# The query product of a filtered-attention block: 16-bit parts with a scale made on the chip, in place of rounded 32-bit parts

**Trace summary.** How to read it: one execution, slowest core, us unless ns; L and a number is a source line. 1 busy time by engine, 2 the same in 40 slices (tenths; PEclk the granted TensorE clock), 3 DMA queues, 4 the chain that set the end, 5 groups by cost and what they waited for, 6 DMA issues and landing times.

```text
span 945.2 us, 14241 instructions
## 1 busy us (share of the span) xinstructions
PE 839.8 (89%) x5042; PEld 560.4 (59%) x5042; DVE 698.8 (74%) x1577; ACT 607.3 (64%) x926; POOL 271.3 (29%) x294
## 2 busy tenths in 40 slices
PE   5564769999999997999999999999999999999374
PEld 4454638888999985555555555555555555554163
DVE  5997858998899982577777776777777777755453
ACT  5887946643444552687776876877867768766133
POOL 3335046640665562011221211111222211111300
PEclk9986969999999998999999999999999999999766
DMA  6459965500232115223033051230240521000199
GB/s 191 135 174 229 238 169 197 184 5 6 104 126 73 67 58 160 55 87 102 1 96 93 17 159 43 88 105 4 88 114 27 148 60 43 7 1 21 60 381 359
DMA packets 58543, 101.04 MB, mean 107 GB/s; under 512 B 6422, under 2 KB 37194, under 8 KB 58344
## 3 DMA queue, kind: packets, MB, share of 16 engines
q1 hardware_dynamic: 38936, 50.91, 18.3%
q0 software_dynamic: 13664, 38.93, 14.2%
q10 hardware_dynamic: 5872, 10.29, 2.8%
HBM read 51.76 MB, written 53.47 MB: 111 GB/s over the span
## 4 chain that ended last, share of the span: by engine, by line
PE 75%; DVE 6%; DMA 5%; issue 3%; ACT 2%; POOL 1%; ACTq 0%; POOLq 0%; SPq 0%; DVEq 0%
PE banks L1379 25%; PE banks L1396 25%; PE banks L1319 6%; DMA out_dram<-planar 3%; PE banks L1258 3%; PE banks L1311 3%; PE banks L1193 2%; PE banks L1409 2%; PE banks L1363 2%; PE banks L1185 2%; DVE hi L867 2%; PE banks L1250 1%; DVE m L874 1%; ACT planar L714 1%; PE banks L1320 1%
## 5 line engine op out<-in xcount | busy, mean ns | idle before, releaser
L1396 PE MATMUL banks<-h_hl,w_hl 128*128 128x480 f16 x1152 | 264.2, 366 | 0.5 <-DVE y L1108 0.5
L1379 PE MATMUL banks<-x_hl,w_hl 128*128 128x480 f16 x1152 | 264.4, 366 | 0.0
L500 POOL DMA_INDIRECT token_y<-y_rows,number x96 | 107.2, 1117 | 422.9 <-DVE y_rows L1126 404.2
L1099 DVE TENSOR_TENSOR h_hl<-h,h_hl 128x480 f16<-128x480 f32 x192 | 125.7, 655 | 131.5 <-ACT h L654 127.6
L653 ACT ACTIVATE h_hl<-banks,b_here,units 128x480 f16<-128x480 f32 x192 | 143.9, 749 | 121.2 <-PE banks L1379 119.0
L1396 PEld LDWEIGHTS banks<-h_hl,w_hl 128*128 128x128 f16 x1152 | 112.6, 98 | 121.4 <-issue 1.5
L1379 PEld LDWEIGHTS banks<-x_hl,w_hl 128*128 128x128 f16 x1152 | 112.6, 98 | 105.4 <-DVE x_hl L1085 0.2
L654 ACT ACTIVATE h<-banks,b_here,units 128x480 f32<-128x480 f32 x192 | 142.8, 744 | 0.0
L489 POOL DMA_INDIRECT slot_rows<-ut,slot x56 | 58.5, 1045 | 71.1 <-DVE slot L990 57.7
L1319 PE MATMUL banks<-wv,fc 128*128 128x256 f32 x288 | 73.0, 385 | 0.0
L1185 PE MATMUL banks<-ident,work 128*128 128x128 f32 x288 | 44.5, 306 | 21.4 <-DMA work<-in_x 8.3
(11 more groups left out here) (164 smaller groups left out, 1423.0 us busy)
## 6 DMA issues: line engine op xcount, KB each, us to landing
w_raw<-in_w SPq DMA_DIRECT2D x16, 1024.0 KB, 6.4
slot_rows<-ut POOLq DMA_DIRECT2D x8, 1590.0 KB, 24.6
rows<-slot_rows SPq DMA_DIRECT2D x24, 496.9 KB, 6.9
work<-in_x SPq DMA_DIRECT2D x18, 512.0 KB, 3.8
token_y<-ut POOLq DMA_DIRECT2D x6, 1536.0 KB, 7.2
y_in<-token_y SPq DMA_DIRECT2D x18, 512.0 KB, 11.9
out_dram<-planar ACTq DMA_DIRECT2D x18, 512.0 KB, 6.7
ut<-in_inv SPq DMA_DIRECT2D x18, 96.0 KB, 2.5
```

The costliest lines, as they stand in the source:

```text
L500: pool.indirect_dma_start(out=token_y[:, :], out_offset=bass.IndirectOffsetOnAxis(number[m % PAIR][:, j:j + 1], 0), in_=y_rows[m % 2][:, j ...
L1099: dve.tensor_tensor(part[:, 1, :], h32[f % 2][:, :], part[:, 0, :], ALU.subtract).then_inc(h_lo, 1)
L1379: last = pe.matmul(o, w1_hl[b][:, wp, u, f * P:(f + 1) * P], x_hl[m % 2][:, xp, u, :], start=n == 0, stop=n == 5)
L1396: last = pe.matmul(banks[:, 3 + u, 0:STEP], w2_hl[b][:, wp, f, u * P:(u + 1) * P], part[:, hp, :], start=f == 0 and wp + hp == 0, stop=f = ...
```

**Timings so far.**

| what | value |
| --- | --- |
| median of three runs | 949.6 us |
| profiled execution, its own time | 946.99 us |
| its span | 945.2 us |
| TensorE matmul busy | 839.8 us (89%) |
| VectorE busy | 698.8 us (74%) |
| ScalarE busy | 607.3 us (64%) |
| GpSimd busy | 271.3 us (29%) |
| query product, 432 matmuls of 128x256 (L1258) | from 136.2 to 213.2 us |
| first `split_root` to last, VectorE (L867, L869) | from 132.8 to 209.4 us |
| TensorE, from the waves of one chunk to those of the next in the query stage (starts at 154.56 and 158.74 us) | 4.18 us |

**Task.**

```python
# B, C, H, W = 1, 256, 96, 96; x is normalised over C, then:
def _conv1x1(x, w, b):
    return jnp.einsum('oc,bchw->bohw', w, x) + b[None, :, None, None]
FQ = _freq_filter(fuse[0], 'high_pass')      # |inverse transform of a few low waves|, one value per channel and pixel
FK = _freq_filter(fuse[0], 'low_pass')
fuse_Query = _conv1x1(FQ, Wq, bq)            # the query product: Wq is 256 x 256, over 9216 pixels
fuse_Key = _conv1x1(FK, Wk, bk)
Fuse_Q_mask = max over rows of fuse_Query.reshape(H, C * W)
mask_KQ = jax.nn.softmax(mask_KQ, axis=0)    # over an axis of length 1: all ones
mask = (mask_KQ @ Fuse_Q_mask).reshape(B, C, H, W)
fuse_Value = _conv1x1(fuse, Wv, bv)
x = x + fuse_Value + fuse_Value * mask
# then a layer norm, a router over 8 experts with a capacity, two matmuls per expert, and a residual
```

**Change tried.** The weights and the roots of the query product are held as two 16-bit parts each. A scale is made for the weights in the first stage: peaks of the weights and of the bias are taken on VectorE, a matmul with ones sums them over the partitions (`bound_query`), and small VectorE steps make the unit from it. The weights' two parts and the bias's two parts are then made there, before the statistics of the first chunk. The split of the weights between the second stage and the coefficients goes away. The root carries a gain of 8, and the factor is taken out in the pass that adds 1 to the mask.

```diff
-        wq_hl = sb("wq_hl", [P, 2, KC, C], F32R, query_scope)
+        wq_hl = sb("wq_hl", [P, 2, KC, C], F16, query_scope)
...
-        hi = [sb(f"hi{b}", [P, KC, CHUNK], F32R, roots_scope) for b in range(2)]
-        lo = [sb(f"lo{b}", [P, KC, CHUNK], F32R, roots_scope) for b in range(2)]
+        hi = [sb(f"hi{b}", [P, KC, CHUNK], F16, roots_scope) for b in range(2)]
+        lo = [sb(f"lo{b}", [P, KC, CHUNK], F16, roots_scope) for b in range(2)]
...
-                act.activation(work[2 + m][:, :], work[2 + m][:, :], ACT.Sqrt).then_inc(root_ready, 1)
+                act.activation(work[2 + m][:, :], work[2 + m][:, :], ACT.Sqrt, scale=Q_GAIN * Q_GAIN
+                               ).then_inc(root_ready, 1)
...
                     dve.wait_ge(const_v, 4)
+                    dve.tensor_reduce(peaks_q[:, 0:KC], w_qv[:, :, 0:C], AXX, ALU.max, apply_absolute_value=True
+                                      ).then_inc(q_peaks, 1)
+                    dve.tensor_reduce(unit_q[:, 3:4], bias_raw[:, 0, :], AXX, ALU.max, apply_absolute_value=True
+                                      ).then_inc(q_peaks, 1)
+                    dve.wait_ge(q_peaks, 2)
+                    dve.tensor_scalar(peaks_q[:, KC:KC + 1], unit_q[:, 3:4], 16.0, None, ALU.mult).then_inc(q_peaks, 1)
+                    dve.wait_ge(q_bound, 1)
+                    dve.tensor_reduce(unit_q[:, 0:1], banks[:, 7, 0:KC + 1], AXX, ALU.max).then_inc(q_unit, 1)
+                    dve.wait_ge(q_unit, 1)
+                    dve.tensor_scalar(unit_q[:, 0:1], unit_q[:, 0:1], 1.0 / TOP, TINY, ALU.mult, ALU.max
+                                      ).then_inc(q_unit, 1)
+                    dve.wait_ge(q_unit, 2)
+                    dve.reciprocal(unit_q[:, 1:2], unit_q[:, 0:1]).then_inc(q_unit, 1)
+                    dve.tensor_scalar(unit_q[:, 2:3], unit_q[:, 0:1], 1.0 / Q_GAIN, None, ALU.mult).then_inc(q_unit, 1)
+                    dve.wait_ge(q_unit, 4)
+                    dve.tensor_scalar(unit_q[:, 3:4], unit_q[:, 1:2], Q_GAIN, None, ALU.mult).then_inc(q_unit, 1)
+                    dve.tensor_scalar(wq_hl[:, 0, :, :], w_qv[:, :, 0:C], unit_q[:, 1:2], None, ALU.mult
+                                      ).then_inc(q_parts, 1)
+                    dve.wait_ge(q_parts, 1)
+                    dve.scalar_tensor_tensor(wq_hl[:, 1, :, :], w_qv[:, :, 0:C], unit_q[:, 1:2], wq_hl[:, 0, :, :],
+                                             ALU.mult, ALU.subtract).then_inc(q_parts, 1)
+                    dve.wait_ge(q_unit, 5)
+                    dve.tensor_scalar(bias_hi[:, 0, :].bitcast(F32), bias_raw[:, 0, :], unit_q[:, 3:4], None, ALU.mult
+                                      ).then_inc(q_parts, 1)
+                    dve.wait_ge(q_parts, 3)
+                    dve.tensor_copy(bias_hi[:, 1, 0:C // 2].bitcast(F16), bias_hi[:, 0, :].bitcast(F32)
+                                    ).then_inc(q_parts, 1)
+                    dve.wait_ge(q_parts, 4)
+                    dve.tensor_tensor(bias_q[:, :], bias_hi[:, 0, :].bitcast(F32), bias_hi[:, 1, 0:C // 2].bitcast(F16),
+                                      ALU.subtract).then_inc(q_parts, 1)
+                    dve.wait_ge(q_parts, 5)
+                    dve.tensor_copy(bias_q[0:1, :], bias_hi[0:1, 1, 0:C // 2].bitcast(F16)).then_inc(q_parts, 1)
+                    dve.tensor_copy(ones_q[:, :], ones1[:, :]).then_inc(q_parts, 1)
...
-            dve.tensor_copy(wq_hl[:, 0, :, :], w_qv[:, :, 0:C]).then_inc(const_v, 1)
-            dve.wait_ge(const_v, 5)
-            dve.tensor_tensor(wq_hl[:, 1, :, :], w_qv[:, :, 0:C], wq_hl[:, 0, :, :], ALU.subtract).then_inc(const_v, 1)
             dve.tensor_copy(wv[:, :, :], w_qv[:, :, C:]).then_inc(const_v, 1)
...
-                dve.tensor_scalar(gate1[:, n * PERIOD:(n + 1) * PERIOD], m8[:, 0:PERIOD], 1.0, None, ALU.add
-                                  ).then_inc(gate_steps, 1)
+                dve.tensor_scalar(gate1[:, n * PERIOD:(n + 1) * PERIOD], m8[:, 0:PERIOD], unit_q[:, 2:3], 1.0, ALU.mult,
+                                  ALU.add).then_inc(gate_steps, 1)
...
+            def bound_query(k, m, over):
+                if k == 0:
+                    pe.wait_ge(q_peaks, 3)
+                    pe.matmul(banks[:, 7, 0:KC + 1], ones1[:, :], peaks_q[:, 0:KC + 1], start=True, stop=True
+                              ).then_inc(q_bound, 1)
+                if k == 1:
+                    pe.wait_ge(q_unit, 1)
...
-            unrolled(NCH, 2, [(0, turn_x), (2, turn_f)])
+            unrolled(NCH, 2, [(0, turn_x), (1, bound_query), (2, turn_f)])
...
-                return pe.matmul(out_tile, ones2[:, :], bias, start=False, stop=True)
+                return pe.matmul(out_tile, ones_q[:, :], bias, start=False, stop=True)
...
-                                lo[m][:, :, j * P:(j + 1) * P], wq_hl, biases[:, 0, :])
+                                lo[m][:, :, j * P:(j + 1) * P], wq_hl, bias_q[:, :])
```

More of the change, by code:

```diff
@@ L63 @@
 TINY = 1e-30
+Q_GAIN = 8.0
 NORM = 256.0
@@ L123, in program @@
         ones2 = sb("ones2", [P, P], F32R, one)
+        bias_q = sb("bias_q", [P, C], F16, one)
+        ones_q = sb("ones_q", [P, P], F16, one)
+        peaks_q = sb("peaks_q", [P, 4], F32, one)
+        unit_q = sb("unit_q", [P, 4], F32, one)
         bias_scope = ExitStack()
@@ L211, in program @@
         consts_loaded = sem("consts_loaded")
+        q_peaks = sem("q_peaks")
+        q_bound = sem("q_bound")
+        q_unit = sem("q_unit")
+        q_parts = sem("q_parts")
         tables_loaded = sem("tables_loaded")
@@ L317, in program @@
         u_rows = [ut[:, CT * b:CT * b + CT, :] for b in range(3)] + [ut_last[:, :, :]]
-        MADE, CONSTS, TABLES, CONST_V, ROUTED, PLACED = 11, 2, 4, 7, 8, 6
+        MADE, CONSTS, TABLES, CONST_V, ROUTED, PLACED = 11, 2, 4, 5, 8, 6
         BLANKS = (ROWS // P + NT) // BLANK
@@ L1264, in query @@
                     pe.wait_ge(const_v, CONST_V)
+                    pe.wait_ge(q_parts, 7)
                 pe.wait_ge(fq_lo, k + 1)
```

**Estimate beforehand.** VectorE was taken to bound the first stage, and the GpSimd and VectorE loop, not the products, the query stage. 949.6 + 4.4 - 1.1 - 0.3 = 952.6 us; predicted 952.4 us, range 948.3 to 954.6.

**Effect.** New time over old: 1.0049, so close to no change.

The kernel after takes 954.28 us (median of five runs, 953.01 to 955.62), the kernel before 948.99 us beside it (947.9 to 950.56). The ratio is 1.0049, with a 95% interval of 1.0035 to 1.0063: by the ratio the change costs about 4.7 us (3.3 to 6.0), by the two medians 5.3 us. The profiled execution of the kernel after took 955.62 us, its slowest; its span is 953.9 us against 945.2 us before. These two executions stand 8.7 us apart, more than the kernels do. The table has 6.52 us of it at the first step on the mask. The rest arises in the experts' stage, which the change does not touch: from its first to its last quantised weights it took 483.0 us in the profile before and 485.3 us in this one, but 482.9 us in a second profile of the kernel after.

A forecast was written before the change was run, and what follows sets the result against it.

The forecast's parts named there:

- The preparation: First stage, VectorE ahead of the first statistics: some fifteen instructions and a TensorE round trip, 4.9 us, 0.5 absorbed, +4.4 us.
- The split of the weights that goes away: Before the coefficients: cast and subtraction, standing on the chain, disappear from VectorE, -1.1 us.
- The cast to 16 bits: Query stage, VectorE: as fast as the old cast and held up by GpSimd in the same way, loop about 4.35 us.
- The query stage's saving: Query stage: products are not the limit, so faster matmuls save only in the last chunk, about 0.3 us.
- The strongest way to a faster kernel: Query stage: cast runs without waiting for GpSimd, 17 chunks save 0.4 us each, 6.8 us, giving 945.8 us; faster 0.14.

**Why the prediction's direction and range held, and where its sum was short.**

The main cause of the slowdown is the preparation of the scale and the 16-bit parts on VectorE ahead of the first statistics. It makes the first stage end 5.0 us later, and this delay reaches the end of the kernel by way of a wait: the third wave product stands until its piece of the wave table has landed, and that piece has to get past 12.7 MB of blank rows (the preset contents of the routing buffer `slot_rows`), whose writes are issued towards the end of the first stage. Three measurements show it. With the preparation put in and the query product left on 32-bit parts, the kernel took 956.07 us against 951.5 us before, ratio 1.0043 (1.0025 to 1.0061); the whole change measured 1.0049 and, again, 1.0055. With the 16-bit parts alone and no preparation it took 950.58 us, ratio 0.9991 (0.9976 to 1.0006). With five buffers for the table in place of two, so that its first pieces are loaded ahead of the blank rows, the old and the new kernel both came to 0.9975 of the kernel before (0.9961 to 0.9988 and 0.9960 to 0.9989, on two chips): without the wait the change costs 0.0 us, within about 1.9 us either way.

**The preparation, forecast at 4.9 us with 0.5 us absorbed, +4.4 us: right in mechanism, slightly small.** It took 5.2 us (9.66 to 14.87 us), and the first stage ended 4.99 us later (84.99 to 89.98 us). Nothing was absorbed ahead of the first range reduction: it started 6.92 us after the first statistics before and 6.97 us after. The first statistics themselves started 4.91 us later and not 5.2, as the bias, ahead of which VectorE stands, landed 0.3 us earlier in the execution after (7.89 against 8.19 us). VectorE's busy time filled the whole stretch from 40 to 60 us in both traces, so next to nothing could be made up there. The stall after the matmul over the partitions was 0.68 us where 0.5 us was allowed.

**The split of the weights that goes away, forecast at -1.1 us: it came to 0.5 to 1.2 us, and then counted for nothing in the new kernel's executions that were profiled.** The copy of the value weights, next in line on VectorE, did come 1.05 us earlier, measured from the last quantising pass in the first pair of traces (118.22 to 121.59 us before, 123.23 to 125.55 us after). But 0.27 us was lost at the copy behind it, which now waited for TensorE, and 0.23 us at the wait for TensorE ahead of the waves (0.75 us against 0.52 us), so the first wave was 4.48 us later where the stage had been 4.99 us later. In the pair with five table buffers that last wait was shorter in the new kernel, and the saving was 1.18 us. What was saved ahead of the third wave was saved ahead of a wait: the third wave stood until its table landed.

**The cast to 16 bits, forecast as fast as the old one and held up by GpSimd: right.** It took 2.00 us beside GpSimd's addition and 0.68 us with GpSimd idle; the old one 0.68 us at its shortest. GpSimd's last 15 starts are 4.33 us apart on average ((209.34 - 148.68) / 14), and the last 14 of before 4.37 us ((202.21 - 145.36) / 13). TensorE's pace could fall from about 4.2 to 3.93 us a chunk and this bought little, as said. The Trainium skill, "SBUF — State Buffer", section "Who interferes with whom", has it that a cast or a copy of VectorE that uses both of its ports and an instruction of GpSimd hold a shared port pair in turn, each for its whole length. The trace agrees: the cast that began 0.91 us into GpSimd's addition ended 0.55 us after it.

**The query stage's saving, forecast at 0.3 us: too small.** From the third wave to the first step on the mask the old kernel took 83.03 us with five table buffers, the new one 81.50 us; where the table was waited for, 81.91 us (old, addresses shifted) and 80.81 us (new). That is 1.1 to 1.5 us: the slightly shorter loop over some 13 chunks gives 0.5 us of it (13 times 0.04 us), and the way from the last cast to the last maximum 0.6 us (5.91 to 5.33 us with five buffers), which is the term forecast at 0.3 us. Up to 0.4 us is not traced to a step.

**The step that failed is one that the sum did not hold: the load of the third piece of the wave table.** The prediction took the wave products as following the coefficients at once, as they did in the only trace it had. The kernel has two buffers for the table, so the third piece is asked for only when the first wave is done, and it then has to share the DMA engines with the blank rows. A later first stage moves their writes as well, and the third wave is then tied to their end and not to the coefficients: in five of the eight traces, of the two kernels and their variants, it waited, 6.1 to 7.3 us, and there its load landed between 1.2 us before and 0.4 us after the last blank row. The load issued behind the first wave took 2.3 us where the blank rows had 1.9 us left to write (the old kernel's trace), 8.4 us where they had 8.7 us left, and 9.1 to 11.2 us where they had 8.7 to 12.9 us left (the other six traces). The blank rows ended at 128.7 us in the old kernel's trace and at 140.0 us in the new one's: 5.0 us from the later issue and 6.3 us from a slower pace in that execution. The old program is not free of this: with nothing but four unused tiles added it took 951.91 us (ratio 1.0000) and its third wave waited 6.79 us. On one chip the parts add up like this, old kernel with five buffers (no wait) against new kernel with two (wait), at the first step on the mask:

| term | us |
| --- | --- |
| first stage ends later, 85.28 to 90.24 | +4.96 |
| from there to the first wave, 40.31 to 39.36 | -0.95 |
| from first to third wave, 6.16 to 11.25 | +5.09 |
| from third wave to the mask, 83.03 to 80.81 | -2.22 |
| sum, 214.78 to 221.66 | +6.88 |

The medians of these two, 947.34 and 954.23 us, are 6.89 us apart. The kernel before, 949.34 us on that chip, stands 2.0 us above the first of them, so by the medians about 2 us of waiting was already in it on average, and 4.9 us are left for the change. With five buffers in both kernels the same four terms are +4.62, -1.18, -0.38 and -1.53 us, together +1.53 us where the prediction's own terms made +3.0 us.

So the forecast of 952.4 us (0.2 us under its own sum, for no stated reason) lay 1.9 us below the measured 954.28 us, within its range up to 954.6 us. That is in part luck. The delay of the first stage was foreseen for the right reason, but the savings behind it were larger than forecast, and without the wait no slowdown clear of zero was measured; the wait that the sum did not hold made up for them and more. The strongest way to a faster kernel, a cast that does not wait for GpSimd, did not happen.

What stays open: why the blank rows are written at 198 to 244 GB/s (stretches of 10 us between 90 and 120 us) in one execution and another, and in how many executions of the old kernel the third wave waits. The address shift is not needed for the slow pace: with the old addresses and five buffers the last blank row landed 51.7 us after its issue, against 54.0 us with the shifted ones. The preparation alone with five buffers was not run, so its cost without the wait is known only together with the savings of the 16-bit parts.

**What to carry to other kernels.**

Work on an operand's format costs what it takes on the engine that does it, at the place where it stands: 5.2 us of small VectorE steps put ahead of a stage that VectorE fills came out at the end of the stage as 5.0 us, while a product that is 6% faster a chunk came out as 1.1 to 1.5 us in the traces, and not clear of zero in the times, because another loop set the pace. Before counting a later start as a plain shift, look for bulk transfers that it starts and for small loads that have to get past them; a load that landed just in time in one trace may be a wait in the next. Where a trace's own time is below all the timed runs, as with 946.99 us here, its waits need not be the typical ones.

**What the runs showed of the hardware that was not expected.**

- The same bulk write of blank rows, 12.7 MB in eight transfers, had its last transfer land 44.3 us after issue in one execution and 50.6 to 54.2 us in seven others, with the DMA engines busy all the time. The load of 96 KB that had to get past it took 9.1 to 10.2 us in the five traces in which the third wave waited for it, where the median load of the same size took 2.5 us in the kernel before and 3.7 us in the kernel after.
- TensorE's granted clock was at 0.50 of full speed, 1.2 GHz, between 130 and 140 us in the kernel before, after it had stood waiting between the waves; the first query products of both kernels fell into such a stretch, 0.21 us a matmul against 0.11 to 0.12 us later. At that clock the 16-bit products had no visible advantage (0.21 us each, like the 32-bit ones); at full clock a matmul took 0.110 us with 16-bit parts and 0.117 us with 32-bit parts.
